# Samples out of reach, one image at a time: one branch per image, a table of one image built in SBUF, 9 gathers a row

### What does this kernel compute?

```python
def deform_conv(x, w_off, b_off, w, b):              # x: 8 x 32 x 128 x 128
    o1, o2, m = split(conv3x3(x, w_off) + b_off, 3)  # 27 channels
    dy, dx = offsets of the 9 taps from (o1, o2); mask = sigmoid(m)
    py = row - 1 + ky + dy;  px = col - 1 + kx + dx
    # four neighbours of (py, px), zero outside the image, bilinear weights
    val = v00*(1-wy)*(1-wx) + v01*(1-wy)*wx + v10*wy*(1-wx) + v11*wy*wx
    return einsum(val * mask, w) + b
x = x + relu(batch_norm(deform_conv(group_norm(x))) * gamma + beta)
```

### What was edited?

The pass over two groups becomes a pass over eight images. Each engine reads `far_order` once per image and skips the whole image where it is zero. Otherwise it loads one padded image on 32 partitions in four transfers, makes the whole table of this image in SBUF by 256 transposes (evicted by VectorE and ScalarE in turn), stores it in 8 transfers, and walks over the 32 row blocks of that image. A noted block takes 9 gathers a row; the buffers hold all four rows. All ranks are computed at once ahead of the pass. The copy of columns on ScalarE (`xcol`) is gone. The five loads ahead for the output stage are issued after the pass. The code of offsets, weights and matmuls of a noted block is the same on a quarter of the data; it is left out below, apart from the gathers and the VectorE work on them.

```diff
-        x_table = nc.dram_tensor("x_table", (NB, H, W * 2 * C), F32).ap()
-        x_entries = x_table.rearrange("n y (x f) -> (n y x) f", f=2 * C)
+        x_table = nc.dram_tensor("x_table", (H, W * 2 * C), F32).ap()
+        x_entries = x_table.rearrange("y (x f) -> (y x) f", f=2 * C)
...
-        def far_units(eng, turn, body):
-            with eng.Fori(0, NUF) as i:
-                rank = eng.value_load(far_rank[0:1, bass.ds(i, 1)], min_val=0, max_val=NUF)
-                with eng.If(rank > 0):
-                    body(i, eng.value_load(far_rank[0:1, bass.ds(i, 1)], min_val=1, max_val=NUF))
+        def far_image(eng, e, m, turn, table, body):
+            order = eng.value_load(far_order[0:1, m:m + 1], min_val=0, max_val=B)
+            with eng.If(order > 0):
+                o = eng.value_load(far_order[0:1, m:m + 1], min_val=1, max_val=B)
+                table(m, o)
+                with eng.Fori(0, NUF) as i:
+                    rank = eng.value_load(far_rank[0:1, bass.ds(i + m * NUF, 1)], min_val=0, max_val=B * NUF)
+                    with eng.If(rank > 0):
+                        body(m, i, eng.value_load(far_rank[0:1, bass.ds(i + m * NUF, 1)], min_val=1, max_val=B * NUF))
+                    eng.sem_inc(turn, 1)
+                eng.drain().then_inc(image_done[e], 1)
+                for other in ENG:
+                    if other != e:
+                        eng.wait_ge(image_done[other], o)
...
-            for g in range(G):
-                if g == 1:
-                    for k in range(FB):
-                        again(k)
-                meet(sp, "sp")
-                def load_pad():
-                    sp.dma_start(fpad[:, 2:H + 2].rearrange("p r q -> p (r q)"), xn_g[g, :, xn_rows]).then_inc(fpad_in[g], 16)
-                    sp.wait_ge(fpad_in[g], 16)
-                def chunk(n, u, first=False):
-                    sp.wait_ge(xtab_ready[g], n * XF + (XF + HEAD))
+            meet(sp, "sp")
+            def table(m, o):
+                for k in range(NB):
+                    sp.dma_start(fpad[:, 2 + k * SR:2 + (k + 1) * SR].rearrange("p r q -> p (r q)"),
+                                 xn_dram[m, :, (k * SR + 1) * PADW:((k + 1) * SR + 1) * PADW]).then_inc(fpad_in, 16)
+                for k in range(W // XF // 2):
+                    sp.wait_ge(xtab_dve, o * (W // XF // 2) + k)
+                    sp.wait_ge(xtab_act, o * (W // XF // 2) + k)
                     sp.sem_inc(sp_turn, 1)
-                    sp.dma_start(x_table[:, :, bass.ds(n * (XF * 2 * C), XF * 2 * C)].rearrange("n y k -> y n k"),
-                                 xtab[:, u].rearrange("p (n k) -> p n k", n=NB)).then_inc(xtab_stored[g][u], 16)
-                    if not first:
-                        sp.wait_ge(xtab_stored[g][u], (n - u) * 8 + 16)
-                        sp.sem_inc(sp_turn, 1)
-                far_table(sp, sp_turn, chunk, load_pad)
-                meet(sp, "sp")
...
-                sp.sem_inc(f_done[g], 1)
-                far_units(sp, sp_turn, body)
-                meet(sp, "sp")
+                    n = 2 * XF * 2 * C
+                    sp.dma_start(x_table[:, k * n:(k + 1) * n], xtab[:, k * n:(k + 1) * n]).then_inc(xtab_stored, 16)
+                sp.wait_ge(xtab_stored, o * (16 * (W // XF // 2)))
+                sp.sem_inc(sp_turn, 1)
...
+            sp.sem_inc(f_done, 1)
+            for m in range(B):
+                far_image(sp, "sp", m, sp_turn, table, body)
+            for k in range(FB):
+                again(k)
+            meet(sp, "sp")
...
-            for g in range(G):
-                for r in (0, 1, H + 2, H + 3):
-                    pool.memset(fpad[:, r, :], 0.0)
-                meet(pool, "pool")
-                meet(pool, "pool")
-                def body(i, rank):
-                    pool.wait_ge(f_idx[g], rank)
+            for r in (0, 1, H + 2, H + 3):
+                pool.memset(fpad[:, r, :], 0.0)
+            meet(pool, "pool")
+            def table(m, o):
+                pool.wait_ge(xtab_stored, o * (16 * (W // XF // 2)))
+                pool.sem_inc(pool_turn, 1)
+            def body(m, i, rank):
+                pool.wait_ge(f_idx, rank)
+                pool.sem_inc(pool_turn, 1)
+                for r in range(TS):
+                    for k in range(K2):
+                        pool.indirect_dma_start(xg[:, r, k, :], None, x_entries,
+                                                bass.IndirectOffsetOnAxis(ap=xidx[:, r * K2 + k:r * K2 + k + 1], axis=0))\
+                            .then_inc(f_gath[r], 16)
+                for r in range(TS):
+                    pool.wait_ge(f_gath[r], rank * (K2 * 16))
                     pool.sem_inc(pool_turn, 1)
-                    for r in range(TS):
-                        if r >= 2:
-                            pool.wait_ge(f_used[g], rank * TS + (r - 2))
-                            pool.sem_inc(pool_turn, 1)
-                        for s in range(NR):
-                            pool.indirect_dma_start(xg[:, r % 2, s, :], None, x_entries,
-                                                    bass.IndirectOffsetOnAxis(ap=xidx[:, r * NR + s:r * NR + s + 1], axis=0))\
-                                .then_inc(f_gath[g][r], 16)
-                    for r in range(TS):
-                        pool.wait_ge(f_gath[g][r], rank * (NR * 16))
-                        pool.sem_inc(pool_turn, 1)
-                far_units(pool, pool_turn, body)
-                meet(pool, "pool")
+            for m in range(B):
+                far_image(pool, "pool", m, pool_turn, table, body)
+            meet(pool, "pool")
...
-                def chunk(n, u, first=False):
-                    if not first:
-                        act.wait_ge(xtab_mm[g], (n - 1) * XF)
-                        act.sem_inc(act_turn, 1)
-                    act.activation(xcol[:, u].rearrange("p x y -> p y x"), fpad[:, 2:H + 3, bass.ds(n * XF + 2, XF)],
-                                   ACT.Copy).then_inc(xcol_ready[g], 1)
...
+            def table(m, o):
+                for k in range(1, W // XF, 2):
+                    act.wait_ge(xtab_mm, o * (W // XF) + k)
+                    act.activation(xtab[:, k * CH:(k + 1) * CH], ps[:, 4 + k % 4, :], ACT.Copy).then_inc(xtab_act, 1)
...
+            dve.tensor_copy(is_far[:, 2].rearrange("p (m s i) -> p m s i", m=B, s=NB),
+                            ps[:, 0, 0:NB * B * NU].rearrange("p (s m i) -> p m s i", s=NB, m=B))
+            dve.tensor_scalar(is_far[:, 0], is_far[:, 2], 1.0, None, ALU.min)
+            dve.drain()
+            dve.tensor_copy(is_far[:, 1], is_far[:, 0])
+            dve.tensor_reduce(img_far[:, 0], is_far[:, 0].rearrange("p (m n) -> p m n", m=B), AX_X, ALU.max)
+            dve.drain()
+            dve.tensor_copy(img_far[:, 1], img_far[:, 0])
+            def ranks(of, to, n):
+                while step < n:
+                    dve.tensor_tensor(of[:, 3 - a, step:], of[:, a, step:], of[:, a, :n - step], ALU.add)
+                    dve.tensor_copy(of[:, 3 - a, :step], of[:, a, :step])
+                dve.tensor_tensor(to, of[:, a], of[:, 0], ALU.mult)
+            ranks(is_far, far_rank[:, :], B * NUF)
+            ranks(img_far, far_order[:, :], B)
...
+            def table(m, o):
+                for k in range(0, W // XF, 2):
+                    dve.wait_ge(xtab_mm, o * (W // XF) + k)
+                    dve.tensor_copy(xtab[:, k * CH:(k + 1) * CH], ps[:, 4 + k % 4, :]).then_inc(xtab_dve, 1)
...
+                for r in range(TS):
+                    dve.wait_ge(f_gath[r], rank * (16 * K2))
+                    dve.sem_inc(dve_turn, 1)
+                    gv = xg[:, r].rearrange("p n (k f) -> p (n k) f", f=C)
+                    dve.tensor_tensor(gv, gv, w4d[:, r * K2:(r + 1) * K2, :].rearrange("p n k -> p (n k)").unsqueeze(2)
+                                      .broadcast_to([P, K2 * 4, C]), ALU.mult)
+                    dve.drain()
+                    if r:
+                        dve.wait_ge(f_valt, rank * TS + (r - 1))
+                    dve.tensor_reduce(valx[:, :].rearrange("p (n f) -> p n f", f=C),
+                                      xg[:, r].rearrange("p n (k f) -> p n f k", f=C), AX_X, ALU.add)\
+                       .then_inc(f_val, 1)
+                dve.wait_ge(f_y, rank)
+                dve.sem_inc(dve_turn, 1)
+                dve.bn_stats(fst, fy).then_inc(f_stat, 1)
...
+            def table(m, o):
+                pe.wait_ge(fpad_in, o * (16 * NB))
+                pe.sem_inc(pe_turn, 1)
+                for k in range(W // XF):
+                    if k >= 4:
+                        half = W // XF // 2
+                        pe.wait_ge((xtab_dve, xtab_act)[k % 2], o * half + (k - 4) // 2)
+                        pe.sem_inc(pe_turn, 1)
+                    for x in range(XF):
+                        for r in range(2):
```

(237 more changed lines are left out.)

102 lines of the change are left out of this document (5 added, 97 removed).

### What does the profiler show before the change?

The page is one execution under the profiler, slowest core; times in us unless marked ns, Lnnn a source line. Parts: engine busy times, 40 slices in busy tenths (PEclk is TensorE's granted clock), DMA queues, the critical chain, the costliest instruction groups (busy, mean ns, idle before and its releaser), DMA issues.

```text
span 6715.7 us, 154502 instructions
## 1 busy us (share of the span) xinstructions
PE 4596.3 (68%) x62102; PEld 2578.5 (38%) x62103; DVE 4302.0 (64%) x5672; ACT 2602.4 (39%) x4591; POOL 4392.9 (65%) x4258
## 2 busy tenths in 40 slices
PE   2344368877887788887888888888878888872100
PEld 2222234444444444444444444444444444442000
DVE  3544467777777777777777777777777775542121
ACT  1111134444444444444444444444444444541001
POOL 2777777777777777777777777777777772000520
PEclk8556579998999799988998898889889898996555
DMA  3122122212221222221222222222211111104127
GB/s 109 28 57 58 30 62 61 60 39 66 54 61 45 65 48 61 51 65 45 60 51 65 48 60 51 58 50 61 57 43 45 36 36 47 28 15 179 42 64 227
DMA packets 343036, 400.88 MB, mean 60 GB/s; under 512 B 78808, under 2 KB 214872, under 8 KB 340952
## 3 DMA queue, kind: packets, MB, share of 16 engines
q1 hardware_dynamic: 206680, 247.23, 12.4%
q0 software_dynamic: 135680, 143.93, 10.0%
HBM read 236.91 MB, written 152.38 MB: 58 GB/s over the span
## 4 chain that ended last, share of the span: by engine, by line
PE 39%; DVE 17%; POOL 16%; issue 10%; DVEq 6%; DMA 6%; ACT 5%; PEldq 1%; SPq 1%; ACTq 0%; PEld 0%; POOLq 0%
POOL big L590 13%; PE ps L1436 10%; PE ps L1458 6%; PE ps L1467 5%; PE ps L1481 4%; PE ps L1341 3%; PE ps L1372 2%; POOL big L611 2%; DVEq L1026 2%; ACT big L723 2%; PE ps L1492 2%; PE ps L1422 2%; DVE big L1055 2%; DVE big L1025 2%; ACT big L742 2%
## 5 line engine op out<-in xcount | busy, mean ns | idle before, releaser
L590 POOL DMA_INDIRECT big<-kv_table,big x4096 | 4242.9, 1036 | 1353.8 <-issue 1244.2
L1436 PE MATMUL ps<-big,cst 32*64 32x256 f32 x18432 | 937.2, 420 | 292.0 <-ACT big L723 140.0
L1055 DVE TENSOR_TENSOR big<-big,ps 128x512 f32<-128x512 f32 x1152 | 722.9, 683 | 571.5 <-PE ps L1436 561.2
L723 ACT ACTIVATE big<-ps 128x512 f32<-128x512 f32 x1152 | 606.8, 597 | 986.5 <-PE ps L1436 980.4
L1436 PEld LDWEIGHTS ps<-big,cst 32*64 32x64 f32 x18432 | 513.1, 143 | 812.2 <-issue 759.6
L1458 PE MATMUL ps<-big,wgt 128*128 128x512 f32 x1026 | 635.3, 710 | 0.4 <-issue 0.4
L673 ACT ACTIVATE big<-big 128x1024 f32<-128x1024 f32 x256 | 270.6, 1057 | 914.2 <-DVE big L1019 914.1
L1467 PE MATMUL ps<-big,wgt 128*128 128x512 f32 x1152 | 535.3, 612 | 26.2 <-DVE gm L895 22.3
L989 DVE TENSOR_TENSOR big<-big 128x1024 f32<-128x1024 f32 x256 | 314.0, 1226 | 353.7 <-DMA big<-kv_table,big 334.0
L1382 PE MATMUL ps<-cst,big 128*128 128x128 f32 x2048 | 333.0, 316 | 224.0 <-ACT big L673 223.9
L1481 PE MATMUL ps<-big 64*32 64x144 f32 x16384 | 393.5, 325 | 117.8 <-DVE big L1064 72.8
(11 more groups left out here) (153 smaller groups left out, 6502.4 us busy)
## 6 DMA issues: line engine op xcount, KB each, us to landing
kv_table<-big SPq DMA_DIRECT2D x64, 1024.0 KB, 6.8
big<-kv_table,big POOLq DMA_INDIRECT x4096
big<-x SPq DMA_DIRECT2D x128, 256.0 KB
xn_dram<-big SPq DMA_DIRECT2D x8, 2112.0 KB
y_dram<-big SPq DMA_DIRECT2D x65, 256.0 KB, 2.0
x_dram<-big SPq DMA_DIRECT2D x64, 256.0 KB
big<-y_dram SPq DMA_DIRECT2D x32, 512.0 KB, 4.3
big<-x_dram SPq DMA_DIRECT2D x32, 512.0 KB, 5.5
```

The source lines that it names most:

```text
L590: pool.indirect_dma_start(gat[:, n % GB, s, :], None, kv_entries[m % 2], bass.IndirectOffsetOnAxis(ap=idx[:, j * NS + s:j * NS + s + 1], a ...
L723: act.activation(wide[:, r], ps[:, bank["wide", e * KG + r], :], ACT.Copy).then_inc(wide_ev, 1)
L1055: dve.tensor_tensor(samp.rearrange("p (b m k) s -> p m b k s", b=NB, m=KG)[:, r, b:b + 2, k], wide[:, r].rearrange("p (b s) -> p b s", b=2 ...
L1436: ins = pe.matmul(ps[a * 64:(a + 1) * 64, bank[name, e * KG + r], b * NQ * PP:(b + 1) * NQ * PP] .rearrange("p (q s) -> p q s", s=PP), c(n ...
```

### How fast was the old version?

| | before |
|---|---|
| time, median of 3 runs | 6722.69 us (6720.87 to 6727.55) |
| the profiled execution's own time | 6717.48 us |
| its span | 6715.7 us |
| granted TensorE clock, mean | 0.822 |
| PE busy | 4596.3 us (68%) |
| DVE busy | 4302.0 us (64%) |
| POOL busy | 4392.9 us (65%) |
| ACT busy | 2602.4 us (39%) |
| L611, the gathers from the pixel table | x144, 147.1 us busy |
| last convolution unit of the main part stored from | 6025.00 us |
| ranks of the first group written | 6044.72 us |
| statistics loaded from | 6500.26 us |
| first output stored from | 6514.08 us |

### What was expected?

It took the path from ranks to statistics as serial, nothing overlapping, with 144 gathers issued one after another: -143 - 16 - 46 - 57 - 6 + 16 + 3 = -249, giving 6474 us, between 6448 and 6502.

### What happened to the run time?

Faster: a run takes 3.5% less time than it did.

| | before | after |
|---|---|---|
| time, median | 6723.9 us (4 runs, 6720.87 to 6727.55) | 6486.11 us (4 runs, 6482.11 to 6491.68) |
| ratio after / before | | 0.9647 (95% interval 0.963 to 0.9663) |
| the profiled execution's own time | 6717.48 us | 6491.68 us |
| its span | 6715.7 us | 6489.9 us |
| granted TensorE clock, mean | 0.822 | 0.828 |

The kernel became 238 us faster. The work ahead of it is the same in both kernels, yet in seven profiled executions of this study it began anywhere between 6039 and 6054 us, so stages are compared from that moment on. The pass took 475.0 us before (6039.07 to 6514.08) and takes 233.9 us now (6054.31 to 6288.21), 241.1 us less. From the first output store to the end it is 201.6 us before and 201.7 now.

What follows compares the result with a forecast made beforehand.

Steps and rivals of the forecast that it cites:

- the allowance of 2 us a skip: Pass over eight images: each of seven skipped images estimated at 2 us, because thirty-two empty blocks took under 60 us.
- The work behind and ahead of the gathers shrinks: 16 us: Around the far block's gathers: the last row's VectorE reduction, 7.96 us, and smaller work shrink as well, -16 us.
- The empty first group goes, seven skips of 2 us come: -46: First group without a far block: 60.4 us of empty loop and meetings go, seven skipped images come, -46 us.
- The table goes from 108 us to 51: Table: a quarter of the load about 11 us, 256 smaller transposes 42, last store beside the loop, -57 us.
- The issue of ten loads ahead of the pad load goes: -6: Ahead of the table: the issue of ten loads no longer stands there, -6 us.
- longer rank scans: +3: Rank computation: longer scans add 3 us.
- The loop within the image stays: Loop within the far image: unchanged, 18.5 us before the body and the rest after it.
- The statistics load queues behind the ten moved loads: +16: End of the pass: the statistics load, 2.2 us before, queues behind ten moved loads of 5 MB, +16 us.
- The rival: table, loop and gathers run for four images, near 6990 us: Far block far in all four images, about 178 us each, against one group's 455; slower by over 0.2%: 0.03.

### Why was the prediction right, and which steps of it missed?

The prediction said 6474 us, 249 us less than before, with a range of 6448 to 6502; the kernel took 6486.11 us. The pass, from VectorE's first work on the flags to the first output store, became 241.1 us shorter (475.0 to 233.9). The main cause is as the prediction said. One block of 4 rows in one image (the far image, the sixth) is computed with gathers that GpSimd issues one after the other, 1.3 us each, and the change issues 36 where there were 144. The stretch from the first gather to VectorE's weighting of the last row fell from 192.4 to 46.6 us, 145.8 of the 241.1; the prediction had 143. With the gathers of the three other images left out of the kernel before, and nothing else changed, the kernel took 6591.77 us against 6729.75, and the pass became 134.0 us shorter. The remaining 12 us go with the smaller VectorE work, which in that run mostly bound a row, and with buffers for all four rows; no run separates these two.

That the total came so near is in part luck. TensorE's jumps over code that was not used took 17.7 us of the pass that the prediction did not have. Against that stood the allowance of 2 us a skip, transposes 11 us faster than estimated and a shorter way to the block.

*The work behind and ahead of the gathers shrinks: 16 us.* It was 14.4 us (20.9 to 8.6 and 9.8 to 7.7).

*The empty first group goes, seven skips of 2 us come: -46.* The first half is nearly right. The 60.4 us of waiting that it was read from belong to GpSimd and begin before the ranks are written; from the ranks to GpSimd's next memset it is 55.4 us. A branch around the empty loop alone took 45.7 us out of the pass of the kernel before; the rest, meetings and one jump of TensorE, had no run of its own. The price of the skips is the step that failed. It was set from an empty row block of the old loop, under 2 us, as if to skip a whole image cost no more. On SyncE that was enough: 6.3 us for five skips, reads included. TensorE took 3.8 to 9.7 us for the branch alone in each of seven, because its code for one image is long and straight (256 transposes and the block's matmuls): 34 us with the reads between them for the five images ahead of the far one, and 12 us for the two behind. With this code left out behind the seven branches, none of them took more than 0.23 us, the pass became 17.7 us shorter, and the kernel took 6463.17 us in place of 6486.11. With no other image in the program on any engine it took 6459.79 us and the pass was 25.5 us shorter; the 8 us between the two runs are what else the skips cost. The Trainium skill has the mechanism ("Runtime: NRT & Kernel Launch", Instruction fetch mechanics): instructions are fetched in sequence in blocks of 16 KiB, and a taken branch to code outside what is loaded waits for a fetch by DMA. The trace agrees: from 6072 to 6102 us, while TensorE jumped, the changed kernel's instruction queue moved 8 packets with 0.13 MB, 16 KB each, and in the 30 us ahead of the transposes of the run with the short code it moved one:

```profile
q8 instruction: 8, 0.13, 2.2%
```

The kernel before had shown it as well, on the chain that ended last: TensorE's first jump over the body took 3.64 us and the next 0.21. The prediction's price for a skip did not use it:

```profile
6047.86 3.64 PEldq L317
...
6052.95 0.21 PEldq L317
```

*The table goes from 108 us to 51.* The load was sized nearly right, 11 us: it landed 11.4 us after its last transfer was issued, 13.7 after the first. The transposes are faster than the estimate, 31.0 us in place of 42, since one on 32 partitions and 32 columns starts every 121 ns and none waits for a buffer. But 14.2 us passed between the landing and the first of them, in which TensorE was still jumping. From the first issue of the pad load to the last transpose it is 58.8 us. The two errors partly cancel, and 8 us remain.

*The issue of ten loads ahead of the pad load goes: -6; longer rank scans: +3.* The ten issues had taken 5.0 us (6100.21 to 6105.18). From the flags to the last rank it took 5.8 us before and takes 10.4 now, +4.6.

*The loop within the image stays.* It stayed, 1.55 us an iteration, but the 18.5 us ahead of the block became 13.5, mostly because the first jump over the body took 0.4 us in place of 3.9.

*The block's first matmuls stay.* This was not a term of the sum, and it cost 5.4 us. They took 10.3 us before and 15.7 us now, 18 instructions in both, on 128 partitions before and on 32 now. The reason is the granted clock. The lines show a stretch, its length and the busy us (and instructions) of TensorE's matmuls, TensorE's weight loads, VectorE, ScalarE and GpSimd; then the granted clock, the DMA share and GB/s. The kernel before:

```profile
6140.00:6216.00 76.00, 47.88 (x248) 35.38 (x246) 43.98 (x125) 28.42 (x14) 0.00 (x0) 0.75 0.59 221
6216.00:6233.00 17.00, 0.00 (x0) 0.00 (x0) 0.00 (x0) 0.00 (x0) 0.00 (x0) 0.50 0.01 3
6233.00:6244.00 11.00, 10.27 (x18) 4.16 (x18) 0.00 (x0) 0.22 (x1) 0.00 (x0) 0.77 0.00 0
```

The changed kernel:

```profile
6101.00:6132.00 31.00, 30.55 (x254) 30.42 (x253) 5.54 (x8) 4.59 (x8) 0.00 (x0) 0.50 0.30 120
6132.00:6145.00 13.00, 0.00 (x0) 0.00 (x0) 0.00 (x0) 0.18 (x1) 0.00 (x0) 0.50 0.10 41
6145.00:6161.00 16.00, 15.72 (x18) 5.81 (x18) 0.00 (x0) 0.19 (x1) 0.00 (x0) 0.50 0.00 0
```

In the kernel before the clock had risen during the transposes of 128 by 128 (0.75), fell to 0.50 while TensorE ran the loop, and rose again during the 18 matmuls (0.77): the longest record of one is 1214 ns, the median 592. Now it stays at 0.50, 1.2 GHz, through the transposes of 32 by 32 and through the matmuls, at 1056 ns each. Whether that is owed to the transposes ahead or to the 32 partitions of the matmuls themselves is not shown; no run separates them.

*The statistics load queues behind the ten moved loads: +16.* The two stages of the end grew by 17.5 us. Part of that is TensorE's last two jumps, which ended at 6269.9 us, beside the issue of the loads. Without the other images in the program, where these jumps are gone, the same two stages were 13.3 us longer than in the kernel before, so the size was nearly right; the other 4 us go with the skips of the last two images. With the ten loads issued in the middle of the pass instead, the pass became only 2.5 us shorter: 6.6 us were won at the end and 4.5 lost ahead of the transposes, where TensorE's jumps took longer beside the loads.

*The rival: table, loop and gathers run for four images, near 6990 us.* It did not happen; 36 gathers are one image. The 455 us that it took for one group are the way from the ranks to the statistics load and hold both groups.

### What carries over to other kernels?

Where one engine issues many small indirect transfers one after the other, count them on the path: here each was worth 1.3 us, and three quarters of them were for data that nobody needed. A branch can be cheap on one engine and dear on another, by the code that it jumps over there; here it was dear on TensorE alone, 3.8 us and more against some 50 ns. Look at the branch's own rows on the engine with the longest code, also for the first pass of a loop, and keep long unrolled work out of blocks that are usually skipped. An "issue" piece of the chain between a landed load and its first user asks where that engine's sequencer was: here it was 14.2 us of TensorE jumping.

### What was not expected of the hardware?

- A taken branch of TensorE's sequencer took 0.21 us where it jumped over little code, or over a loop body that it had jumped over just before, and 3.8 to 9.7 us over one image's code. The longest ones ran beside loads: 9.7 us beside the pad load and 7.1 beside the ten loads of the output stage; with these issued in the middle of the pass one took 11.1 us.
- On SyncE, whose branch took 45 ns, a skip with the read of the order took 1.3 us on average.
- 256 transposes of 32 by 32 behind each other, TensorE busy for 31.0 us, did not raise the granted clock from 0.50; in the same place 256 transposes of 128 by 128, busy for less than two thirds of the time, had a mean of 0.75.
- A load of 2.1 MB to 32 partitions in four transfers was there 11.4 us after the last issue and 13.7 after the first; 8.4 MB to 128 partitions, behind 5 MB of other loads, took 29.6 us.
- The same work ahead of the pass ended up to 15 us apart in seven profiled executions, six times the difference that the loads in the middle of the pass made there.
